# Gated cross-attention block: dummy turns of TensorE and the order of the prologue's work on ScalarE and VectorE

## The diff under test

Dummy turns: six are put between the turn of the gains and the turn of the context, and the four behind the turn of the context become six. ScalarE copies the second half of batch 0's keys before it makes z, and squares the keys of batch 0 before xn_high(0). VectorE does wq_low(0) ahead of the scales and xn_whole(0), and wq_low(1) ahead of xn_low(0). The query norms of tiles 4 to 7 are worked out in tile 1 of the loop instead of tile 2.

```diff
-        NORMS = {2: 1, 6: 2, 9: 3}
+        NORMS = {1: 1, 6: 2, 9: 3}
...
@@ ScalarE
             context_turned()
             keys(0, (0,))
             first_norm()
+            keys(0, (1,))
             first_z(0)
-            keys(0, (1,))
             wq_high(0)
             wq_high(1)
+            squared_keys(0)
             xn_high(0)
-            squared_keys(0)
             keys(1)
             squared_keys(1)
             values(0)
...
@@ VectorE
             context_turned()
             first_stats(0, CT)
             first_norm()
+            wq_low(0)
             scales()
             xn_whole(0)
-            wq_low(0)
+            wq_low(1)
             xn_low(0)
-            wq_low(1)
             key_sums(0)
             key_sums(1)
             xn_whole(1)
...
@@ TensorE
             pe.wait_ge(consts, 1)
             keep_busy(20)
             turn_gains()
+            keep_busy(6)
             context_turn()
-            keep_busy(4)
+            keep_busy(6)
             keys(0)
             keys(1)
             turn_scales()
```

## The program it belongs to

```
x = x + tanh(g_xattn[0]) * xattn(layernorm(x), ctx, ...)
x = x + tanh(g_ffn[0])   * ffn(layernorm(x), Wm, Wp, Wc1, Wc2)

xattn:  xn = layer_norm(x, ln_in_g, ln_in_b); cn = layer_norm(context, ln_ctx_g, ln_ctx_b)
        q = xn @ Wq;  k, v = split(cn @ Wkv)           # 16 heads of 64
        k, v = concat(k, null_k), concat(v, null_v)    # 77 + 1 keys
        q = l2_normalize(q) * q_scale;  k = l2_normalize(k) * k_scale
        out = softmax(q k^T * 8) v @ Wo
        return layer_norm(out, ln_out_g, ln_out_b)
ffn:    three steps of relu(x Wm^T, masked) Wp^T; a step's mask is a top-k of candidates;
        once too few entries of the mask are new, x stays as it is
```

## Where the time went without the edit

| | before |
|---|---|
| median of 3 runs | 329.67 us (329.43 to 331.36) |
| the profiled execution's own time | 329.67 us |
| its span in the profile | 327.8 us |
| PE busy | 319.8 us (98%) |
| PEld busy | 283.8 us (87%) |
| DVE busy | 223.3 us (68%) |
| ACT busy | 164.7 us (50%) |
| POOL busy | 120.3 us (37%) |
| mean granted TensorE clock | 0.997 |

### One profiled run, no edit

How to read it: one execution, slowest core, us unless ns; L and a number is a source line. 1 busy time by engine, 2 the same in 40 slices (tenths; PEclk the granted TensorE clock), 3 DMA queues, 4 the chain that set the end, 5 groups by cost and what they waited for, 6 DMA issues and landing times.

```text
span 327.8 us, 5036 instructions
## 1 busy us (share of the span) xinstructions
PE 319.8 (98%) x1881; PEld 283.8 (87%) x1881; DVE 223.3 (68%) x513; ACT 164.7 (50%) x339; POOL 120.3 (37%) x121
## 2 busy tenths in 40 slices
PE   7999999999999999999999999999999999999995
PEld 6498898789888998898888799998889998889994
DVE  3499985465878878887787964568576765543680
ACT  3699754484455455654665534325455425541411
POOL 3442011015423653685316743151440522930121
PEclk9999999999999999999999999999999999999998
DMA  7990000070000000000000000000000029000012
GB/s 268 379 313 7 1 2 0 6 252 0 0 2 0 3 0 0 3 1 0 2 1 2 0 0 2 0 2 0 0 3 1 2 61 241 19 0 2 0 66 68
DMA packets 10003, 14.02 MB, mean 43 GB/s; under 512 B 1243, under 2 KB 8825, under 8 KB 9849
## 3 DMA queue, kind: packets, MB, share of 16 engines
q1 hardware_dynamic: 9905, 13.66, 13.1%
q0 software_dynamic: 64, 0.01, 0.0%
q10 hardware_dynamic: 8, 0.00, 0.0%
HBM read 11.58 MB, written 2.10 MB: 42 GB/s over the span
## 4 chain that ended last, share of the span: by engine, by line
PE 85%; DVE 9%; ACT 2%; DMA 1%; issue 1%; ACTq 0%; POOL 0%; POOLq 0%
PE ps L1468 18%; PE ps L1470 18%; PE ps L1469 18%; PE ps L1634 11%; PE ps L1636 5%; PE ps L1656 5%; PE ps L1605 3%; PE ps L1542 2%; PE ps L1587 2%; DMA rows<-in_L_xattn_ln_ctx_b_dram 1%; DVE small L1095 1%; PE ps L1671 1%; DVE small L1118 1%; DVE kn L1231 1%; PE ps L1488 1%; PE ps L1823 1%
## 5 line engine op out<-in xcount | busy, mean ns | idle before, releaser
L569 POOL TENSOR_TENSOR E<-E,small 128x1248 f32<-128x1248 f32 x16 | 36.4, 2277 | 85.1 <-DVE small L1155 85.1
L1634 PE MATMUL ps<-VW,ph 128*128 128x512 f32 x160 | 58.7, 403 | 0.0
L831 ACT ACTIVATE ph<-ps 128x512 fp32r<-128x512 f32 (+1 forms) x48 | 23.6, 526 | 60.8 <-PE ps L1656 60.8
L1636 PE MATMUL ps<-VW,pl 128*128 128x256 f32 x160 | 44.9, 281 | 0.0
L1197 DVE TENSOR_TENSOR pl<-ps,ph 128x512 fp32r<-128x512 f32 (+1 forms) x48 | 27.4, 599 | 20.6 <-ACT ph L831 20.6
L1634 PEld LDWEIGHTS ps<-VW,ph 128*128 128x128 f32 x160 | 30.1, 188 | 6.9 <-issue 0.2
L1468 PE MATMUL ps<-Ah,xnh 128*128 128x390 f32 (+1 forms) x96 | 33.9, 353 | 0.0
L1469 PE MATMUL ps<-Al,xnh 128*128 128x390 f32 (+1 forms) x96 | 33.8, 352 | 0.0
L1470 PE MATMUL ps<-Ah,xnl 128*128 128x390 f32 (+1 forms) x96 | 33.8, 352 | 0.0
L1146 DVE TENSOR_TENSOR E<-ps,small 128x390 f32<-128x390 f32 (+1 forms) x48 | 27.1, 586 | 7.2 <-PE ps L1470 6.4
L1636 PEld LDWEIGHTS ps<-VW,pl 128*128 128x128 f32 x160 | 30.3, 189 | 0.3
(11 more groups left out here) (208 smaller groups left out, 791.1 us busy)
## 6 DMA issues: line engine op xcount, KB each, us to landing
Wkv_s<-in_L_xattn_Wkv_dram SPq DMA_DIRECT2D x2, 1024.0 KB, 6.8
resid<-in_x_dram SPq DMA_DIRECT2D x4, 512.0 KB, 8.0
w_c<-in_L_ffn_Wc_dram SPq DMA_DIRECT2D x2, 768.0 KB, 7.8
out_dram<-yo SPq DMA_DIRECT2D x3, 512.0 KB, 7.9
wq_raw<-in_L_xattn_Wq_dram SPq DMA_DIRECT2D x1, 1024.0 KB, 8.3
wqT<-in_L_xattn_WqT_dram SPq DMA_DIRECT2D x1, 1024.0 KB, 11.9
Wo_s<-in_L_xattn_Wo_dram SPq DMA_DIRECT2D x1, 1024.0 KB, 14.3
wp_raw<-in_L_ffn_Wp_dram SPq DMA_DIRECT2D x1, 1024.0 KB, 5.6
```

The lines of the kernel that those rows point to most:

```text
L569: pool.tensor_tensor(E[:, t % 2, 0:PACK].rearrange("p (h j) -> p h j", h=HEADS), E[:, t % 2, 0:PACK].rearrange("p (h j) -> p h j", h=HEADS ...
L831: act.activation(ph[:, k0:k1, :], ps[:, BT[n % 2], 0:P * (k1 - k0)].rearrange("p (m t) -> p m t", t=P), ACT.Copy).then_inc(p_hi, 1)
L1634: pe.matmul(ps[:, BV, :], ph[:, m, :], VW[b][:, m, :, :].rearrange("p a c -> p (a c)"), start=m == 0, stop=False)
L1636: mm = pe.matmul(ps[:, BV, 0:D], pl[:, m, :], VWh[b][:, m, :], start=False, stop=m == KT - 1)
```

## Timing with the edit

Slower: a run takes 0.53% more time than it did.

| | before | after |
|---|---|---|
| median of 20 runs each | 329.76 us (329.29 to 331.38) | 331.66 us (331.09 to 333.49) |
| ratio to before | 1 | 1.0053 (95% interval 1.0040 to 1.0066) |
| span of the profiled execution | 327.8 us | 329.9 us |
| PE, DVE busy | 319.8, 223.3 us | 321.1, 224.6 us |

The change made the kernel slower by half a per cent: 1.75 us by the ratio, 1.90 us between the medians, where 0.63 us was forecast and 331.4 us was the upper end of the range.

What follows compares the result with a forecast made beforehand. The prediction took the head to be bound by a relay from TensorE (context turn, keys) to an almost never idle VectorE. Dummies +0.65, reordering +0.05 and norms +0 gave +0.7 us: 330.3 us, range 329.3 to 331.4.

Steps and rivals of the forecast that it cites:

- the edit that was priced at nothing: Loop, query norms of tiles 4 to 7 one tile sooner: TensorE is full, so +0, at worst some tenths' wait in tile 1.
- The dummies' price: Head, six dummy turns before the context's turn: 0.11 us each, 0.65 us straight onto the path, keys at about 8.3.
- they can buy no speed: Head, dummy turns: the 16 key matmuls already run at 0.44 us each, at a granted clock of 1.00.
- the sum's first term: Head, the dummy turns ahead of the context's turn: +0.65 us.
- VectorE's start was put at 15.7 us: Head: VectorE starts with wq_low(0) once ScalarE's half of Wqh is ready, about 15.7 us instead of 15.01.
- The 0.05 us that the sum had for it: Head, reordering of ScalarE and VectorE: +0.05 us; without the dummies the swap would be worth nothing.
- The path: Head, after VectorE's start: same work in another order, 0.7 us later; TensorE 0.65 us late too, no slack.
- The other side of the forecast: Head: wq_low(0) fits VectorE's old idle time, squares come earlier, scaled-keys chain 1.1 us shorter, time 329.2 us; no separate chance.

## Looking back

### Why the prediction missed

**The main cause of the result was in the edit that was priced at nothing.** Working out the query norms of tiles 4 to 7 in tile 1 of the loop instead of tile 2, alone on the kernel before, gave a ratio of 1.0036; taking only that edit back out of the changed kernel brought it from 1.0053 to 1.0009, that is 1.45 of the 1.75 us. The failed step was "nothing waits for them there; no gain, and at worst a wait of some tenths in tile 1". It rested on TensorE being busy 39.72 of 40 us between 60 and 100 us. A full TensorE shows that nothing is to be gained; it does not show how much VectorE can be given before TensorE runs dry. That is read from VectorE's idle time in tile 1: 0.88 and 0.50 us. The moved work put 3.32 us in front of it (with the norms alone, the addition behind the reciprocal went from 84.52 to 87.84 us), TensorE waited 1.27 us for VectorE, and its product of tile 1 started 1.44 us later. The idle time alone would have given 3.32 - 1.38 = 1.94 us; small margins took up the rest, among them 0.23 us by which VectorE's three scalings of the scores ran shorter (1.57 instead of 1.80 us).

**Most of those 3.32 us came of where the work landed.** The norms' first multiply reads two inputs of 64 columns from SBUF. It took 0.23 us in tile 2. In tile 1 it meets GpSimd's multiply of the probabilities (128x1248, 2.28 us), and it ends when that ends: 1.65 us. With GpSimd's multiply cut to one head and everything else as in the changed kernel, it took 0.23 us again, TensorE's product started 1.22 us sooner, and the ratio fell from 1.0053 to 1.0012, by 1.35 us. So 1.2 to 1.35 us of the result are this one meeting of two engines. About 0.2 us is the rest of the moved work: even then the product started 0.44 us behind the matmul before it, where 0.23 is usual. The Trainium skill, page "SBUF — State Buffer", section "SBUF: two separate sides", says that a VectorE operation with two SBUF inputs and a GpSimd operation that reads SBUF exclude each other for a whole instruction, and whichever starts first keeps the other out. By that, the trace agrees: GpSimd began at 85.97, VectorE at 86.67, and VectorE ended 0.07 us after GpSimd.

**The dummies' price was right, their use was missed.** The six dummy turns ahead of the context's turn were put down as 6 x 0.11 = 0.65 us straight on the path, with nothing behind to take it up. The main group of runs went from 329.54 to 330.19 us with the dummies alone, and the keys started at 8.34 us, where 8.3 was forecast. What failed is that they can buy no speed, as the key matmuls already run at 0.44 us each. That was one execution. In about a quarter of the executions of before (16 of 68 over three sets) the time is about 1.5 us longer. The one profile of an execution in such an upper group, with the new order alone, has TensorE's first key matmuls at half rate: 8.35 us for the 16 instead of 7.09. That the upper group of before is of the same kind was not profiled. With the dummies alone none of 12 runs was in it, and the ratio was 1.0004 (0.9989 to 1.0019), not the 1.0020 of the main group. So the sum's first term was 0.65 us for most executions, and by that ratio about 0.15 us on average, with half a microsecond of uncertainty. In the changed kernel with only the norms put back, the low rate fell on the six dummies (1.31 us instead of 0.87) and the keys ran at full rate, which is how dummies can help. They do not rule the upper group out: in that kernel one of 12 runs was in it, and in the changed kernel 2 of 20, 1.9 us above the rest.

**The new order was priced rightly, at nothing, though the working was off in two places.** Alone it gave 1.0001 (0.9981 to 1.0021). VectorE's start was put at 15.7 us, but the terms named for it add up to 15.5 to 15.6; in the changed kernel it was 15.93, of which 0.32 is the late landing of parameters. The 0.05 us that the sum had for it is less than these runs can show. The path was told too simply: the scales behind the first Wql hold TensorE's second turn of x for 1.2 us. That did no harm because two later waits of TensorE, 0.7 us for the scaled keys and 0.3 us for the low part of A, are gone in the same run. The other side of the forecast, that the chain to the first scaled keys shortens by one Wql (1.1 us), did not come: VectorE begins to scale the keys 15.87 us after the first key matmul starts in the changed kernel, against 15.94 in before.

### What to carry to other kernels

Before work is moved earlier on an engine that is not the bottleneck, add up that engine's idle time between there and the next point at which the bottleneck needs it, and set the moved work's whole length, round trips to another engine included, against it. The difference is an estimate and comes out high where other margins help (1.94 us here, 1.44 measured). Then look at what GpSimd does in that stretch: a VectorE operation of 0.2 us with two SBUF inputs can wait for all that is left of the GpSimd operation that it meets (here 1.65 us instead of 0.23). For work at the very start, look at the single run times before calling warm-up turns useless: one profile shows one execution, and the times may fall into groups.

### What was unexpected in the hardware

TensorE's rise to full rate comes at another moment in different executions of the same list of TensorE instructions. In the profile of before the 20 first dummies took 4.06 us, in five of the others 4.53 us, or 0.23 us each, where a dummy at full rate takes 0.11. The last five, which start at 4.78 us both in before and with the new order alone, took 0.81 us in the one and 1.27 in the other; with the new order alone, half rate lasted until 10.8 us (keys 0.85 us apart, then 0.43), although the granted clock of that stretch was reported as 1.00, the level of 2.4 GHz. The doubled pace is what the lower level, 1.2 GHz, would give, so here the pace of equal matmuls is the surer sign. The Trainium skill, page "TensorE: Matmul & The Clock Gate", section "What's actually happening", says that the moment of the rise varies from run to run, by 500 ns either way. That it varies the traces here bear out; the spread is wider: in before the rise came within those last five dummies, before 5.6 us, and with the new order alone, whose TensorE instructions are the same, at 10.8 us. The measurement decides.

A single-input operation was held up as well: the norms' maximum of 64 columns with a constant took 0.62 instead of 0.18 us and ended within 0.05 us of GpSimd's subtraction (86.06 against 86.01). The changed kernel shows it a second time: the same kind of operation on 32 columns, for the keys' norms, took 0.57 instead of 0.18 us and ended at 23.09, as GpSimd's clearing of VB ended (23.05). No run left that GpSimd work out, so the cause is read from the times alone.
